# A graph and expert kernel: normalised rows split into fp16 halves in place and transposed by DMA

## Chip, cores and metric

The kernel runs on one core of one Trainium2 chip, in one launch. The metric is the device time in microseconds; below, a time is the median of the runs shown, and a trace is one execution taken by the hardware profiler.

## What is computed

1250 nodes with 512 features and 20000 directed edges. Rows are normalised, a graph layer gathers neighbours, and an expert layer with top-2 routing follows. The reference, cut:

```python
def _L0_gnn_ref(h, edge_index, W_self, b_self, W_neigh, b_neigh, ln_gamma, ln_beta):
    src, dst = edge_index[0], edge_index[1]
    msg = h[dst] @ W_neigh.T + b_neigh
    neigh = jax.ops.segment_sum(msg, src, num_segments=n) / deg[:, None]
    out = jax.nn.relu(h @ W_self.T + b_self + neigh)
    x = h + out
    return (x - mean) * jax.lax.rsqrt(var + LN_EPS) * ln_gamma + ln_beta
...
x = x + _L0_gnn_ref(_layernorm(x, axis=-1), edge_index, ...)
x = x + _L0_ffn_ref(_layernorm(x, axis=-1)[None], router_w, w1, b1, w2, b2)[0]
```

All is float32. The products are made from fp16 halves: a value a is scaled and written as hi + lo, and a product as hi*hi + hi*lo + lo*hi.

## The kernel before

The 1250 rows are ten tiles of 125 rows. The first stage (lines 615 to 642 on TensorE) runs over tiles t. For each it makes h @ W_neigh (into p_G) and h @ W_self (into p_S): `h_times`, four chunks of 128 features times three fp16 products of 512 columns, and one matmul for the bias, 13 matmuls each. Around the products stand the counts: the edges are turned into a matrix of counts between nodes, in 28 quads (`count(m)`, line 549), each 16 small matmuls of one-hot rows and columns that VectorE makes (`one_hots`, line 865, two duos a quad, six slots). ScalarE copies a quad from PSUM into one of four staging slots (`stage_counts`, line 406), SP writes it to memory and, once all quads of a tile have landed, loads them back as `adj` (lines 287 to 298). The lists BEFORE and AFTER say how many quads stand between the two products of a tile, and behind the second. After that `neighbours(i)` multiplies `adj` with the messages, and router and experts follow.

The matmul wants h with features on the partitions. VectorE writes h_all[:, t] (`norm_x`, line 800); `turn_h(t)` (line 527) transposes it on TensorE in four pieces into PSUM bank p_T, between the two products of tile t - 1; ScalarE writes the high half hT_hi out of PSUM (`turned_high_h`, line 390), and VectorE the low half hT_lo (`turned_low_h`, line 810). There are two buffers, so a tile's halves are made one tile ahead. TensorE waits for hT_lo_done ahead of a tile's first product (line 616).

Every engine's order is written out by hand. SP's queue holds all loads in turn: dst, x tile 0, the neighbour weights, x 1, the self weights, x 2, the bias halves (after bias_done), the affine rows (after win_in), x 3 and 4, w1, router weights, x 5, w2, b1, x 6 to 9, src (lines 254 to 283); then the writes of counts and loads of adj. VectorE runs in each tile: the low half of the message, the turned low half, `norm_x` of the tile two ahead, one-hots, statistics of the tile three ahead. GpSimd makes the inverse deviations and adds the bias row to x.

## Time and profile before

| | us |
|---|---|
| median of 3 runs | 217.44 |
| lowest, highest | 217.16, 217.46 |
| span of the profiled execution, first to last instruction | 212.7 |

The profiled execution has no other time of its own than its span; the runs' device times lie 4.7 us above it. Busy time is a share over stages with different limits, so the page is read by stages: the start to about 13 us, the first stage to 110 us, the rest. The 40 slices of the page are 5.3 us each. Matmul spans overlap: a matmul of 512 columns is listed with 0.38 us and follows the one before by 0.22 us.

### The profile page before, as it was taken

Reading aid. Unit: us, or ns where it says so; the run is one execution under the profiler, and the core shown is the slowest. Engines: PE = TensorE matmul, PEld = TensorE weight load, DVE = VectorE, ACT = ScalarE, POOL = GpSimd, SP = SyncE. Lnnn points to the kernel's source line nnn. Section 1 sums busy time; section 2 is a strip of 40 time slices with the busy share of each in tenths; the row PEclk is TensorE's granted clock in tenths of the full one; section 3 lists DMA queues with packets and bytes.
Section 4 is the critical chain, followed back from the end, with each engine's and each line's share of the span. In section 5 each row is a group of like instructions: output and inputs, shape, how many; then the busy total and the mean of one; then the engine's idle time right before and its main releaser. Section 6 shows DMA issues by size and latency. Waiting matters only on the chain.

```text
span 212.7 us, 3388 instructions
## 1 busy us (share of the span) xinstructions
PE 196.6 (92%) x1187; PEld 135.6 (64%) x1187; DVE 160.3 (75%) x426; ACT 84.6 (40%) x168; POOL 47.8 (22%) x88
## 2 busy tenths in 40 slices
PE   5899999979999999999996999999999999989940
PEld 3755576656777767777664666686676776766720
DVE  2688999985769987999740567589489589988870
ACT  2263332342543333434320133247257347467700
POOL 3381434043005221920000031211211221240000
PEclk9999999988999999999999699999999999999995
DMA  4942453525423342434321000000010020103022
GB/s 136 302 147 100 158 189 121 166 48 126 101 66 92 85 116 45 113 82 100 79 69 59 0 0 5 0 0 3 0 41 7 7 61 33 48 5 94 25 84 89
DMA packets 20886, 15.97 MB, mean 75 GB/s; under 512 B 14771, under 2 KB 15533, under 8 KB 20868
## 3 DMA queue, kind: packets, MB, share of 16 engines
q1 hardware_dynamic: 20736, 15.50, 26.0%
q8 instruction: 10, 0.16, 0.3%
q0 software_dynamic: 96, 0.23, 0.3%
q14 instruction: 8, 0.07, 0.1%
q10 hardware_dynamic: 36, 0.01, 0.0%
HBM read 9.87 MB, written 5.86 MB: 74 GB/s over the span
## 4 chain that ended last, share of the span: by engine, by line
PE 58%; DMA 14%; SPq 8%; DVE 8%; ACT 3%; issue 3%; POOL 2%; DVEq 1%; ACTq 0%
PE p_A L558 10%; DMA counts<-count_stage 6%; PE p_A L520 6%; PE p_S L663 3%; PE p_S L664 3%; PE p_G L663 3%; SPq L257 3%; PE p_G L664 3%; DMA adj<-in_windows,start_u 3%; PE p_S L541 3%; PE p_S L542 3%; PE p_S L543 3%; PE p_G L541 2%; PE p_G L542 2%; PE p_G L543 2%
## 5 line engine op out<-in xcount | busy, mean ns | idle before, releaser
L558 PE MATMUL p_A<-hot_col,hot_row 128*120 128x125 f16 x220 | 29.6, 300 | 1.5 <-ACT count_stage L411 1.5
L558 PEld LDWEIGHTS p_A<-hot_col,hot_row 128*120 128x120 f16 x220 | 26.0, 199 | 5.4 <-issue 3.4
L871 DVE TENSOR_TENSOR hot_row<-iota,key_col 128x480 f16<-128x480 f16 x55 | 25.9, 470 | 4.7 <-PE p_A L558 4.7
L871 DVE TENSOR_TENSOR hot_col<-iota,key_col 128x500 f16<-128x500 f16 x55 | 26.8, 487 | 0.0
L359 POOL TENSOR_SCALAR ve<-squares 125x1 f32<-125x1 f32 x20 | 4.9, 246 | 78.8 <-ACT wn_hi L450 59.8
L411 ACT ACTIVATE count_stage<-p_A 120x500 f16<-120x500 f32 (+1 forms) x28 | 16.2, 579 | 15.3 <-PE p_A L558 9.8
L663 PE MATMUL p_G<-g_hi,adj 125*125 125x512 f16 x50 | 19.1, 382 | 1.6 <-DMA adj<-counts 1.6
L663 PE MATMUL p_S<-g_hi,adj 125*125 125x512 f16 x50 | 20.0, 400 | 0.0
L664 PE MATMUL p_S<-g_lo,adj 125*125 125x512 f16 x50 | 19.8, 396 | 0.0
L664 PE MATMUL p_G<-g_lo,adj 125*125 125x512 f16 x50 | 19.0, 379 | 0.0
L326 POOL TENSOR_SCALAR ve<-mv 125x1 f32<-125x1 f32 x10 | 5.1, 509 | 56.1 <-DVE mv L791 56.1
L450 ACT ACTIVATE wn_hi<-wn_raw,neg_mean 125x512 f32<-125x512 f32 x10 | 7.2, 720 | 25.2 <-DVE neg_mean L784 25.2
L541 PE MATMUL p_G<-wn_hi,hT 128*125 128x512 f16 x40 | 15.9, 398 | 0.0
L541 PE MATMUL p_S<-ws_hi,hT 128*125 128x512 f16 x40 | 15.7, 393 | 0.0
L542 PE MATMUL p_G<-wn_lo,hT 128*125 128x512 f16 x40 | 15.7, 392 | 0.0
L542 PE MATMUL p_S<-ws_lo,hT 128*125 128x512 f16 x40 | 15.7, 392 | 0.0
L543 PE MATMUL p_G<-wn_hi,hT 128*125 128x512 f16 x40 | 15.6, 391 | 0.0
L543 PE MATMUL p_S<-ws_hi,hT 128*125 128x512 f16 x40 | 15.5, 386 | 0.0
L424 ACT ACTIVATE s_all<-p_S 125x512 f32<-125x512 f32 x10 | 6.0, 598 | 22.3 <-PE p_S L547 22.3
L355 POOL TENSOR_TENSOR x_all<-x_all,bet 125x512 f32<-125x512 f32 x10 | 13.5, 1358 | 2.1 <-DVE h_all L784 2.1
L1034 DVE SCALAR_TENSOR_TENSOR x_all<-ws_raw,rstd,x_all 125x512 f32<-125x512 f32 x10 | 7.5, 751 | 6.3 <-POOL rstd L360 6.3
L417 ACT ACTIVATE g_hi<-p_G 125x512 f16<-125x512 f32 x10 | 5.9, 592 | 15.7 <-PE p_G L547 15.7
(157 smaller groups left out, 428.4 us busy)
## 6 DMA issues: line engine op xcount, KB each, us to landing
counts<-count_stage SPq DMA_DIRECT2D x27, 117.2 KB, 4.5
adj<-counts SPq DMA_DIRECT2D x10, 305.2 KB
x_all<-in_x SPq DMA_DIRECT2D x10, 250.0 KB
result<-s_all SPq DMA_DIRECT2D x10, 250.0 KB
wn_raw<-in_w_neigh_t SPq DMA_DIRECT2D x4, 256.0 KB, 5.7
ws_raw<-in_w_self_t SPq DMA_DIRECT2D x4, 256.0 KB, 8.9
w_raw<-in_w_t SPq DMA_DIRECT2D x2, 512.0 KB, 11.7
bet<-in_beta SPq DMA_DIRECT2D x1, 250.0 KB
```

The lines of the kernel that those rows point to most:

```text
L355: pool.tensor_tensor(x_all[:, t, :], x_all[:, t, :], bet[:, :], ALU.add).then_inc(xb_done, 1)
L411: act.activation(count_stage[:, m % STAGE_SLOTS, 0:cols], p_A[m % 2][0:HOT_ROWS, 0:cols], ACT.Copy)\
L450: act.activation(square[:, i % 2, :], of, ACT.Square, bias=neg_mean[:, i % 2, :], accum_out=to[:, i % 2, :]).then_inc(done, 1)
L520: ins = pe.matmul(bank_ap, a(k), b(k), start=(k == 0 and m == 0), stop=(k == n_chunks - 1 and m == len(pairs_) - 1 and bias_pair is None))
L541: pe.matmul(to, hT_hi[:, t % 2, k, :], w_hi[:, k, :], start=(k == 0), stop=False)
L542: pe.matmul(to, hT_hi[:, t % 2, k, :], w_lo[:, k, :], start=False, stop=False)
L543: pe.matmul(to, hT_lo[:, t % 2, k, :], w_hi[:, k, :], start=False, stop=False)
L558: ins = pe.matmul(p_A[m % 2][0:HOT_ROWS, PART * (g % 4):PART * (g % 4 + 1)], hot_row[:, duo % HOT_SLOTS, :, at], hot_col[:, duo % HOT_SLOT ...
L663: pe.matmul(p_N[i % 2][0:ROWS, :], adj[:, b, src_tile], g_hi[:, b, :], start=(b == 0), stop=False)
L664: ins = pe.matmul(p_N[i % 2][0:ROWS, :], adj[:, b, src_tile], g_lo[:, b, :], start=False, stop=(b == TILES - 1))
L871: ins = dve.tensor_tensor(hot[:, q, :, :], iota4[:, first:first + n, :], keys[:, kind:kind + 1, :].broadcast_to([128, n, 2 * WCHUNKS]), AL ...
L1034: dve.scalar_tensor_tensor(out=x_all[:, i, :], in0=centred[:, u, :], scalar=rstd1[:, u, :], in1=x_all[:, i, :], op0=ALU.mult, op1=ALU.add, ...
```

## The change

h is no longer transposed on TensorE. ScalarE writes the high half and VectorE the low half beside it, both from h_all, into `h_split` [128 rows, 3 slots, 2 halves, 512], of which the rows from 125 are cleared once (96 to 127 by a memset on VectorE, ahead of all). SP then issues one transposing DMA per tile (`turn_h` on SP), 128 rows by 1024 values, into `hT`, three slots of eight blocks of 128x128. TensorE waits for that transfer's semaphore ahead of a tile's first product, and has no transposes of h. The halves are made two tiles ahead: tile 0 to 2 at hand-written places in the start, tile t + 2 in the loop's tile t. On SP the first three transfers stand among the loads, the fourth ahead of the first counts write, and tile t's ahead of the write of the first quad behind tile t - 2. The diff, cut:

```diff
@@ -24,6 +24,7 @@
 STAGE_SLOTS = 4
+H_SLOTS = 3
@@ -125,9 +126,9 @@
         ve = sb("ve", [ROWS, 2, 1])
-        hT_flat = sb("hT", [128, 2 * 2 * KC * ROWS], f16)
-        hT_hi, hT_lo = [hT_flat[:, 2 * KC * ROWS * n:2 * KC * ROWS * (n + 1)].rearrange("p (u k n) -> p u k n", u=2, k=KC)
-                        for n in range(2)]
+        h_split = sb("h_split", [128, H_SLOTS, 2, DIM], f16)
+        hT_flat = sb("hT", [128, H_SLOTS * 2 * KC * 128], f16)
+        hT = hT_flat[:, :].rearrange("p (q k n) -> p q k n", q=H_SLOTS, k=2 * KC)
@@ -220,7 +221,8 @@
         var_done, rstd_done, h_done, xb_done = sem("var_done"), sem("rstd_done"), sem("h_done"), sem("xb_done")
-        hT_made, hT_hi_done, hT_lo_done = sem("hT_made"), sem("hT_hi_done"), sem("hT_lo_done")
+        split_cleared, h_hi_done, h_lo_done = sem("split_cleared"), sem("h_hi_done"), sem("h_lo_done")
+        hT_in = [sem(f"hT_in{q}") for q in range(H_SLOTS)]
         g_made, g_hi_done, g_lo_done = sem("g_made"), sem("g_hi_done"), sem("g_lo_done")
@@ -264,6 +266,15 @@
+            def turn_h(t):
+                q = t % H_SLOTS
+                sp.wait_ge(h_lo_done, t + 1)
+                if t >= H_SLOTS:
+                    sp.wait_ge(s_made, t - H_SLOTS + 1)
+                sp.dma_start_transpose(hT[:, q, :, :], h_split[:, q, :, :].rearrange("p a n -> p (a n)"))\
+                    .then_inc(hT_in[q], 16)
+
+            turn_h(0)
             sp.wait_ge(bias_done, 1)
@@ -271,11 +282,13 @@
                 sp.dma_start(to[:, :], row.partition_broadcast(ROWS)).then_inc(affine_in, 16)
+            turn_h(1)
             load_x(3)
...
             load_x(5)
+            turn_h(2)
             sp.dma_start(w2_raw[:, :, :], w2_t.rearrange("(k p) n -> p k n", p=128)).then_inc(w2_in, 16)
@@ -284,8 +297,12 @@
             tile = 0
+            turned = 3
             for m in range(QUADS):
                 groups = quad_groups(m)
+                while turned < TILES and m >= sum(BEFORE[:turned - 1]) + sum(AFTER[:turned - 2]):
+                    turn_h(turned)
+                    turned += 1
                 sp.wait_ge(counts_staged, m + 1)
@@ -387,13 +404,16 @@
-            def turned_high_h(t):
-                act.wait_ge(hT_made, t + 1)
-                if t >= 2:
-                    act.wait_ge(s_made, t - 1)
-                act.activation(hT_hi[:, t % 2, :, :], p_T[:, 0:KC * ROWS], ACT.Copy, scale=SH).then_inc(hT_hi_done, 1)
-
-            turned_high_h(0)
+            def high_h(t):
+                q = t % H_SLOTS
+                act.wait_ge(h_done, t + 1)
+                if t == 0:
+                    act.wait_ge(split_cleared, 1)
+                if t >= H_SLOTS:
+                    act.wait_ge(hT_in[q], 16 * (t // H_SLOTS))
+                act.activation(h_split[0:ROWS, q, 0, :], h_all[:, t, :], ACT.Copy, scale=SH).then_inc(h_hi_done, 1)
+
+            high_h(0)
             for raw, hi, arrived, ks in ((wn_raw, wn_hi, wn_in, range(2, KC)), (ws_raw, ws_hi, ws_in, range(KC))):
@@ -402,6 +422,7 @@
             act.activation(win[:, :, :], win_i.rearrange("p (a b) -> p a b", a=2), ACT.Copy).then_inc(win_f_done, 1)
+            high_h(1)
@@ -418,10 +439,12 @@
                     m += 1
-                if t + 1 < TILES:
-                    turned_high_h(t + 1)
+                if 1 <= t < TILES - 2:
+                    high_h(t + 2)
                 act.wait_ge(s_made, t + 1)
                 act.activation(s_all[:, t, :], p_S[0:ROWS, :], ACT.Copy, scale=1.0 / (SH * SW)).then_inc(s_done, 1)
+                if t == 0:
+                    high_h(2)
                 for _ in range(AFTER[t]):
@@ -524,23 +547,15 @@
-            def turn_h(t):
-                pe.wait_ge(h_done, t + 1)
-                if t >= 1:
-                    pe.wait_ge(hT_lo_done, t)
-                for k in range(KC):
-                    ins = pe.transpose(p_T[:, ROWS * k:ROWS * (k + 1)], h_all[:, t, 128 * k:128 * (k + 1)],
-                                       ident[0:ROWS, 0:ROWS])
-                ins.then_inc(hT_made, 1)
-
             def h_times(t, w_hi, w_lo, n, bank_, made, first_lo=None):
                 to = bank_[0:ROWS, :]
+                h_hi, h_lo = [hT[:, t % H_SLOTS, KC * a:KC * (a + 1), 0:ROWS] for a in range(2)]
                 for k in range(KC):
...
                         pe.wait_ge(w_lo_done, first_lo + k + 1)
-                    pe.matmul(to, hT_hi[:, t % 2, k, :], w_hi[:, k, :], start=(k == 0), stop=False)
-                    pe.matmul(to, hT_hi[:, t % 2, k, :], w_lo[:, k, :], start=False, stop=False)
-                    pe.matmul(to, hT_lo[:, t % 2, k, :], w_hi[:, k, :], start=False, stop=False)
+                    pe.matmul(to, h_hi[:, k, :], w_hi[:, k, :], start=(k == 0), stop=False)
+                    pe.matmul(to, h_hi[:, k, :], w_lo[:, k, :], start=False, stop=False)
+                    pe.matmul(to, h_lo[:, k, :], w_hi[:, k, :], start=False, stop=False)
                 if first_lo == 0:
@@ -609,11 +624,10 @@
-            turn_h(0)
             keep_warm(WARM[2])
...
             for t in range(TILES):
-                pe.wait_ge(hT_lo_done, t + 1)
+                pe.wait_ge(hT_in[t % H_SLOTS], 16 * (t // H_SLOTS + 1))
                 if t >= 1:
@@ -628,8 +642,6 @@
                     ins.then_inc(edges_turned, 1)
-                if t + 1 < TILES:
-                    turn_h(t + 1)
                 if t >= 1:
@@ -807,12 +819,14 @@
-            def turned_low_h(t):
-                dve.wait_ge(hT_hi_done, t + 1)
-                stt(hT_lo[:, t % 2, :, :].rearrange("p k n -> p (k n)"), p_T[:, 0:KC * ROWS], SH,
-                    hT_hi[:, t % 2, :, :].rearrange("p k n -> p (k n)"), ALU.mult, ALU.subtract).then_inc(hT_lo_done, 1)
-
-
+            def low_h(t):
+                q = t % H_SLOTS
+                dve.wait_ge(h_hi_done, t + 1)
+                stt(h_split[0:ROWS, q, 1, :], h_all[:, t, :], SH, h_split[0:ROWS, q, 0, :], ALU.mult, ALU.subtract)\
+                    .then_inc(h_lo_done, 1)
+
+
+            dve.memset(h_split[96:128, :, :, :].rearrange("p q a n -> p (q a n)").bitcast(u32), 0).then_inc(split_cleared, 1)
             dve.wait_ge(dst_in, 16)
@@ -834,7 +848,7 @@
             split_lo(wn_raw[:, 1, :], wn_hi[:, 1, :], wn_lo[:, 1, :], 1)
-            turned_low_h(0)
+            low_h(0)
             for k in range(2, KC):
@@ -892,29 +906,28 @@
                 split_lo(ws_raw[:, k, :], ws_hi[:, k, :], ws_lo[:, k, :], KC + k)
+            low_h(1)
             message_low(0)
-            turned_low_h(1)
             stats_x(2)
...
                 one_hots(duo)
+            low_h(2)
             stats_x(3)
...
                 message_low(t)
-                if t <= 2:
-                    turned_low_h(t + 1)
                 if t + 2 < TILES:
                     norm_x(t + 2)
-                if 2 < t < TILES - 1:
-                    turned_low_h(t + 1)
                 if t == 1:
...
                         duo += 1
+                if t + 2 < TILES:
+                    low_h(t + 2)
                 if t + 3 < TILES:
```

## Rows read from the trace of the kernel before

**Rows 1.** The page: part 1, and the DMA line of the slices.

```profile
PE 196.6 (92%) x1187; PEld 135.6 (64%) x1187; DVE 160.3 (75%) x426; ACT 84.6 (40%) x168; POOL 47.8 (22%) x88
...
DMA  4942453525423342434321000000010020103022
```

**Rows 2.** Windows: busy us of each engine (count), granted clock, DMA share, GB/s.

```profile
45.00:64.00 19.00, 18.22 (x100) 13.09 (x101) 13.12 (x34) 9.18 (x16) 2.18 (x4) 0.91 0.37 86
46.00:48.00 2.00, 2.00 (x13) 1.81 (x13) 1.54 (x4) 1.75 (x5) 0.00 (x0) 0.59 0.13 22
64.00:107.00 43.00, 43.00 (x252) 30.64 (x251) 38.73 (x79) 15.68 (x28) 12.38 (x12) 1.00 0.37 88
83.08:93.47 10.39, 10.39 (x64) 7.56 (x62) 10.36 (x17) 4.02 (x7) 6.83 (x6) 1.00 0.37 80
```

**Rows 3.** The chain that ended last: start us, us, what.

```profile
17.89 0.34 SPq L257
...
34.76 10.29 DMA counts<-count_stage
...
46.96 0.83 PE p_T L532 x4
...
49.50 0.42 PE p_S L542
...
57.86 0.43 PE p_T L532 x4
...
103.83 0.22 PE p_G L541
```

**Rows 4.** Timeline of TensorE's matmuls: start us, us, engine line operation.

```profile
13.10 0.63 PE L541 MATMUL p_G<-wn_hi,hT 128*125 128x512 f16 x1
...
30.31 0.40 PE L541 MATMUL p_G<-wn_hi,hT 128*125 128x512 f16 x1
...
39.98 0.43 PE L541 MATMUL p_G<-wn_hi,hT 128*125 128x512 f16 x1
...
45.78 1.18 PE L558 MATMUL p_A<-hot_col,hot_row 128*120 128x125 f16 x8 [1.54 <-ACT count_stage L411]
...
53.63 0.40 PE L541 MATMUL p_G<-wn_hi,hT 128*125 128x512 f16 x1
```

**Rows 5.** Timeline of VectorE.

```profile
11.09 0.67 DVE L787 SCALAR_TENSOR_TENSOR wn_lo<-wn_raw,wn_hi 128x512 f16<-128x512 f32 x1
...
26.00 0.40 DVE L871 TENSOR_TENSOR hot_col<-iota,key_col 128x500 f16<-128x500 f16 x1
...
96.21 0.40 DVE L871 TENSOR_TENSOR hot_row<-iota,key_col 128x480 f16<-128x480 f16 x1
```

**Rows 6.** Landing times of DMAs: counts writes to 60 us, w1 and w2, counts after 60.

```profile
DMA to landing us min/median/max: 3.2/5.9/10.3
...
DMA to landing us min/median/max: 11.4/11.7/12.0
...
DMA to landing us min/median/max: 2.6/3.8/5.8
```

**Rows 7.** Groups by line, engine, operation and shape: busy us, mean ns, idle before.

```profile
L532 PE MATMUL p_T<-ident,h_all 125*128 125x125 f32 x40 | 7.0, 303 | 0.0
...
L787 DVE SCALAR_TENSOR_TENSOR hT<-p_T,hT 128x500 f16<-128x500 f32 x10 | 6.7, 674 | 2.4 <-ACT hT L394 2.4
...
L787 DVE SCALAR_TENSOR_TENSOR wn_lo<-wn_raw,wn_hi 128x512 f16<-128x512 f32 x4 | 2.6, 680 | 0.0
```

**Rows 8.** Windows on transfers alone: share and GB/s are the last two columns.

```profile
6.00:8.00 2.00, 1.90 (x7) 1.07 (x7) 1.58 (x3) 1.07 (x2) 0.53 (x1) 1.00 1.05 385
108.50:109.00 0.50, 0.50 (x4) 0.29 (x3) 0.47 (x2) 0.00 (x0) 0.00 (x0) 1.00 0.76 184
109.00:109.50 0.50, 0.50 (x4) 0.34 (x3) 0.50 (x1) 0.00 (x0) 0.00 (x0) 1.00 0.40 80
113.50:114.00 0.50, 0.50 (x4) 0.28 (x3) 0.00 (x0) 0.00 (x0) 0.00 (x0) 1.00 0.32 115
```


## The prediction

> **What bounds the kernel now.** I read the page first [rows 1], then busy times by stretch [rows 2], then the chain in order of time [rows 3], then the two timelines on which it turns [rows 4, 5]. The page shows TensorE at 196.6 of 212.7 us. The stretches show where that is a limit. From 64 to 107 us (tiles 5 to 9 of the first stage) TensorE is busy all the time, and VectorE 38.7 of 43 us. From 45 to 64 it is busy 18.22 of 19 us. In that stage the chain runs over TensorE's matmuls, and it includes the transposes of h, for example 0.43 us at 57.86 [rows 3]. An instruction taken out of TensorE there moves the end.
>
> Before 46 us the chain is another. It goes along the DMA-issuing queue of SP (loads of affine rows, x and later weights, from 17.2), and then through one transfer: the first counts write, issued at 34.76, lands after 10.29 us [rows 3]. That is no property of the write: over all writes up to 60 us the landing takes 3.2 at least and 5.9 at the median, after that 2.6 to 5.8 [rows 6]. It is queued behind the x loads, and ScalarE can't reuse its staging slot until it has landed. TensorE waits 1.54 us for that before 45.78 [rows 4], and afterwards runs slow: the granted clock is 0.59 from 46 to 48 us [rows 2], the four transposes take 0.83 in place of 0.43, and matmuls of 512 columns come every 0.43 in place of 0.22 us until 49.9 [rows 3, 4].
>
> **What is removed.** Ten times four transposes with 40 weight loads [rows 7]. They overlap (303 ns each, 7.0 us busy), so their price is read from the chain: 0.43 us a tile at full clock, 0.83 in tile 3. If nothing else moved, nine tiles inside the stage would give 8 x 0.43 + 0.83 = 4.3 us. That is the most that can be won.
>
> **What is swapped.** ScalarE reads h rather than PSUM, 125x512 for 128x500 values; it is busy 9.18 of the 19 us from 45 to 64 [rows 2], so a few hundredths of a microsecond cost nothing. It now also waits for tile t - 3's transfer before it overwrites the slot, with counts queued behind; that transfer was read by TensorE a tile earlier. VectorE's low half is 674 ns now and 680 ns for the same operation out of SBUF [rows 7]: nothing. Its memset of the pad rows runs ahead of 3.27 us, where VectorE has not begun; I price it at nothing, and at most at its length if it ran into the first load. VectorE also loses its waits for ScalarE's half of h, 2.4 us in all [rows 7], and works up to two tiles ahead, so I expect no new stall. The thinnest cover is tile 7's stretch 83.08 to 93.47: VectorE is busy 10.36 of 10.39 us [rows 2]. Were it the bound in the later tiles, the gain there would vanish (a rival below).
>
> **What is added: ten transfers.** Each turns 128 rows by 1024 fp16 (256 KB) into 128x8x128. No transfer of this kind is in the trace. From below: a plain load of 256 KB over all engines at the 385 GB/s of 6 to 8 us [rows 8] occupies them for 0.68 us. From above: the last counts write is 240 pieces of 250 bytes; its part of the DMA share is (0.76 - 0.33) x 0.5 + (0.40 - 0.31) x 0.5 us [rows 8], times 16 engines, some 4.2 engine-us, 17 ns a piece. If the turned rows move in 256 byte pieces, that is 64 per engine, 1.1 us; if in 32 byte pieces at the same price each, 8.9 us. A gain is excluded, since the bytes were not moved before. I take T = 1.1 us (nearest by size of piece) and keep 0.68 to 8.9. SP issues it in 0.3 to 2 us; the plain writes take 0.32.
>
> What hides them is the question, and it has a different answer in three places.
>
> *Steady state, tiles 4 to 9.* The new order puts the low half of tile t behind the one-hots that tile t - 1 needs first. In the old timeline that place is latest against its use for t = 9: right ahead of the one-hot at 96.21 [rows 5], and tile 9's products start at 103.83 [rows 3]. The distance is 7.6 us, less 0.7 for the low half. A counts write lands in 2.6 to 5.8 us there [rows 6]. So it is hidden; cost nothing, gain 0.43 a tile. SP stands in the wait with counts writes behind it: for t = 9 counts 21 and 22 are staged by 93.47, where tile 8 starts [rows 2], and the half is there at 96.9, so they go some 4 us later. Their slots are wanted four quads on, at the end of tile 8, about 102. Hidden as well. SP's second wait there (TensorE through with tile t - 3, whose slot is reused) has long been met.
>
> *The start.* h's low half of tile 0 is made by about 12.45 (after 11.09 + 0.67 and the operation itself [rows 5]). In place of products from 13.10 [rows 4] the transfer is queued behind x tiles 1 and 2. A load of 125 rows keeps the DMA share at 0.32, some five of sixteen engines [rows 8], and the page's slices show 0.4 until 16 us and 0.2 after it [rows 1]; I put the end of x tile 2 at 16.2. Landing at 17.5 to 18.5; I take 18.0. TensorE then idles and starts slow: 12 matmuls and the bias, some 5.0 us in place of 4.0, end 23.0 in place of 17.5. From there to tile 2's products, old distances without transposes: edge transposes and tile 0's second product 3.5, tile 1 both products and two quads 8.2: TensorE is ready for tile 2 at 34.9 (before: 30.31 [rows 4]).
>
> *Tiles 1 to 3: SP's queue and the backlog.* SP now stands still ahead of load x 3 until tile 1's halves are there (about 19.7; before it goes on at 17.9, right behind the affine rows [rows 3]), and ahead of the last weights until tile 2's (edge keys wait for TensorE's start: the old one-hots end at 26.4 [rows 5], now about 31). Up to then the engines have work: before, w1 lands at about 30 and w2 at 35.5 (issues at 18.7 and 23.5, landings of 11.4 and 12.0 us), the first counts write at 45.05 [rows 3, 6]. Each transposing transfer in the queue moves all behind it by T. Tile 2's lands ahead of w2, at 33 to 34.1 + 2T = 35.7: TensorE waits 0.8. The fourth (tile 3) is issued where the first counts write was, so it lands at 45.05, less 0.7 for the counts' own bytes, plus 3T: 44.35 + 3.3 = 47.7. Tile 3's products started at 39.98 [rows 4]. This is the step that decides. TensorE is ready for them at 35.7 + 9.67 - 0.43 = 44.9 and waits 2.8 us more.
>
> **The sum.** From tile 3's start to tile 4's it was 53.63 - 39.98 = 13.65 us [rows 4], with 1.54 of wait and 0.83 of transposes. Without them 11.28. Slow clock: old five matmuls at 0.43 after the wait; now, with 4.1 us of slowness right at the products, nine: + 4 x 0.21 = 0.85. Tile 4 starts at 47.7 + 11.28 + 0.85 = 59.8, in place of 53.63: + 6.2. Five transposes are left to win, - 2.15. Net + 4.05 us. All that follows (last counts, neighbours, router, experts) is unchanged. The trace's span is 212.7 and the median 217.44; the 4.7 us around the span stay. 217.44 + 4.05 = 221.5.
>
> The Trainium skill, "DMA: Bandwidth & Descriptors", section "Queues, rings and completion order", says that each DMA engine takes a queue's descriptors in ring order. The 10.29 us of the first counts write agree with it.
>
> The skill's "VectorE: DVE Perf Modes", section "The three transpose paths", speaks against the change: a 128x128 block of two-byte values takes 390 ns on TensorE and 1309 ns by DMA. Eight blocks one after another would be 10.5 us (an estimate from that page); that is beyond my upper bound from rows, and no row shows it.
>
> **Rivals.**
> 1. The transfers are dear (T of 3 us or more). For: nothing in the trace has their form, and small pieces are what they would be made of. Against: 250 byte pieces cost 17 ns. T = 3 adds 1.9 x 3 = 5.7: 227.2. With T = 5, 233. At 8.9 the engines are full (0.37 share of a tile now, 0.86 more), each tile is DMA bound, over 245. Chance 0.2.
> 2. Tile 3's transfer doesn't stand behind the x loads, or these are taken so much later than TensorE needs nothing from them. Then its landing is about 41, TensorE is not held there, and only the first counts write, 3T later (48.4), holds the sixth quad: restart at 49.0 in place of 45.78. That is + 3.2 - 0.83 - 2.15: 217.7. Against it: all transfers of SP so far land in order. Chance 0.15.
> 3. The other side, faster: the transfers cost the queue nothing (it has gaps that they fill) and tile 3's lands before TensorE is through with tile 2, by 44. TensorE then restarts at 45.78 as before and 0.83 + 5 x 0.43 = 3.0 is won: 214.4. It decides for faster when tile 4's products start before 55.8. For it: a load of 125 rows leaves eleven engines free [rows 8]. Against: a transfer of 128 rows needs the five full ones too. Chance 0.12.
> 4. VectorE becomes the bound in tiles 5 to 9: of 2.15 only some 0.4 remains: 223.3. Chance 0.05, within the range.
>
> **How the numbers follow.** My forecast has 0.48 (219.8 to 224.5, from T = 0.68 with a landing of 46.4 to T = 2). The range for 8 in 10 reaches down over rival 2 to 216.5 and up through T of about 4: 216.5 to 231. About 0.2% (0.43 us) is what a measurement can tell from no change. Faster has rival 3 and a part of rival 2: 0.17; within 0.2%: 0.09; slower: 0.74.
>
> **What would show it.** In the new trace: no transposes of h; the first product matmul at about 18 released by a DMA; a wait of some 3 us ahead of tile 3's first product, released by a DMA and followed by a granted clock below 0.7; the first counts write landing 3T later; no wait of TensorE on a transfer from tile 4 on, and tiles shorter by 0.43 each. What makes it wrong above all is T: its landing time in an idle stretch (tiles 5 to 8) tells it directly. A landing over 7 us there would bring back stalls at every tile.

## The result, and the profile after

| | before | after |
|---|---|---|
| median, us | 217.30 | 228.38 |
| lowest to highest, us | 215.07 to 217.46 | 227.23 to 230.83 |
| span of the profiled execution, us | 212.7 | 226.3 |
| ratio after to before, 95% interval | | 1.0546 (1.0461 to 1.0631) |

Medians and ranges hold every execution; ratios leave out those more than 1.5% above the fastest of the same kernel, here the one of 230.83 us.

The change costs 11.1 us by the medians and 13.6 by the spans of the two traced executions. The two differ by their bases: the traced execution of after took 228.05 us with a span of 226.3, so 1.75 us lie around a span there, not the 4.7 that I had taken for before. In all executions of the experiments it is 1.7 to 1.9 us. By that, the traced execution of before took some 214.5 us, about 3 less than its median (an estimate).

The page after, to be read against [rows 1] (busy time, then the slices of the granted clock and of the DMA engines, packets, and the median landing of counts writes):

```profile
PE 197.5 (87%) x1147; PEld 133.1 (59%) x1147; DVE 160.3 (71%) x427; ACT 85.7 (38%) x168; POOL 51.4 (23%) x88
...
PEclk9999996999999996999997559999999999999995
DMA  4973886996877689539432100000001011002022
...
DMA packets 31445, 18.57 MB, mean 82 GB/s; under 512 B 25331, under 2 KB 26093, under 8 KB 31428
...
counts<-count_stage SPq DMA_DIRECT2D x27, 117.2 KB, 6.5
```

TensorE has forty matmuls less and is as busy in microseconds as before; its share fell because it waits. The DMA engines' digits of the first stage went from 2 to 5 up to mostly 5 to 9. The small packets were 14771 before, so by the difference each transfer made some 1056.

TensorE's waits from 12 to 135 us (who, for what: us in all, times, longest); before, they were 1.6, 1.5 and 0.4 us:

```profile
PE p_G L675 <- DMA adj<-counts: 7.6, 2, 4.7
PE p_G L556 <- DMA hT<-h_split: 7.5, 3, 4.8
PE p_A L573 <- ACT count_stage L432: 0.7, 1, 0.7
```

SP's waits, after, from 37 to 125 us:

```profile
SPq L312 <- DMA counts<-count_stage: 39.4, 15, 5.3
SPq L307 <- ACT count_stage L432: 4.3, 10, 0.6
SPq L274 <- DVE h_split L799: 1.0, 1, 1.0
```

and before, from 34 to 112 us:

```profile
SPq L290 <- ACT count_stage L411: 38.6, 23, 4.1
SPq L295 <- DMA counts<-count_stage: 18.4, 9, 3.8
```

This pair is the finding. Before, SP spent 38.6 us waiting for ScalarE to give it a quad: it had time to spare. Now it waits 4.3 us in all for one, never longer than 0.6. It stands 39.4 us (before: 18.4) in the wait for counts writes to land (line 312, ahead of a load of adj), with quads staged and transfers due behind it. SP's queue has become the pace of the counts.

Two of SP's transfer issues, after (start us, us):

```profile
37.66 6.18 SPq L274 DMA_TRANSPOSE hT<-h_split  x1
...
80.71 4.10 SPq L274 DMA_TRANSPOSE hT<-h_split  x1
```

The chain of work that ended last, after, to be read against [rows 3]:

```profile
12.90 4.82 DMA hT<-h_split
...
37.66 10.57 DMA hT<-h_split
...
71.53 0.34 ACT count_stage L432
71.87 7.00 DMA counts<-count_stage
78.96 0.30 ACT count_stage L432
79.25 6.41 DMA counts<-count_stage
...
109.83 6.71 DMA counts<-count_stage
116.61 0.26 SPq L313
116.92 0.34 SPq L307
117.30 5.59 DMA counts<-count_stage
122.97 4.72 DMA adj<-counts
127.74 0.69 PE p_G L675
```

Up to 37.66 it is what I had described. From 71 us on, where the chain of before ran over TensorE's matmuls up to 107.4 us, it runs in great part over landings of counts writes of 6 to 7 us; before, they took 3.8 at the median and 5.8 at most [rows 6]. It ends with the last write, the last load of adj, and then the product.

Table 1 divides the span at four points of TensorE's timeline. "Last adj product" is the start of the last product that had to wait for adj (in brackets, for how long).

| Table 1, us | tile 4 begins | neighbours begin | last adj product | span |
|---|---|---|---|---|
| before | 53.63 | 110.30 | 116.01 (1.61) | 212.7 |
| after | 58.25 | 115.39 | 127.74 (4.66) | 226.3 |
| difference of the stretch | + 4.6 | + 0.5 | + 6.6 | + 1.9 |

### The profile page after: what moved, and what is told of

Its sections match the earlier page's. It is cut to its first block, busy times and chain, and to the rows that moved or that the text cites. A ratio compares the mean times of both kernels' runs of the same rounds, so it can differ in the third digit from the quotient of the medians.

```text
span 226.3 us, 3317 instructions
## 1 busy us (share of the span) xinstructions
PE 197.5 (87%) x1147; PEld 133.1 (59%) x1147; DVE 160.3 (71%) x427; ACT 85.7 (38%) x168; POOL 51.4 (23%) x88
## 4 chain that ended last, share of the span: by engine, by line
PE 54%; DMA 25%; DVE 9%; SPq 3%; ACT 2%; issue 2%; POOL 1%; DVEq 1%; ACTq 0%
DMA counts<-count_stage 14%; PE p_A L543 8%; DMA hT<-h_split 7%; PE p_A L573 6%; PE p_S L675 4%; PE p_S L676 4%; PE p_G L675 3%; PE p_G L556 3%; PE p_G L676 3%; PE p_G L557 3%; PE p_G L558 3%; PE p_R L543 3%; DMA x_all<-in_x 2%; PE p_D L543 2%; DMA adj<-counts 2%; PE p_T L685 2%
## 5 line engine op out<-in xcount | busy, mean ns | idle before, releaser
L675 PE MATMUL p_G<-g_hi,adj 125*125 125x512 f16 x50 | 19.7, 394 | 7.6 <-DMA adj<-counts 7.6
L885 DVE TENSOR_TENSOR hot_col<-iota,key_col 128x500 f16<-128x500 f16 x55 | 25.8, 468 | 0.0
L556 PE MATMUL p_G<-wn_hi,hT 128*125 128x512 f16 x40 | 17.9, 448 | 7.5 <-DMA hT<-h_split 7.5
L557 PE MATMUL p_G<-wn_lo,hT 128*125 128x512 f16 x40 | 17.0, 425 | 0.0
L558 PE MATMUL p_G<-wn_hi,hT 128*125 128x512 f16 x40 | 16.9, 423 | 0.0
L556 PE MATMUL p_S<-ws_hi,hT 128*125 128x512 f16 x40 | 15.3, 384 | 0.0
L558 PE MATMUL p_S<-ws_hi,hT 128*125 128x512 f16 x40 | 15.1, 379 | 0.0
L557 PE MATMUL p_S<-ws_lo,hT 128*125 128x512 f16 x40 | 15.1, 379 | 0.0
L372 POOL TENSOR_TENSOR x_all<-x_all,bet 125x512 f32<-125x512 f32 x10 | 14.5, 1460 | 2.4 <-DVE h_all L796 2.4
L675 PEld LDWEIGHTS p_G<-g_hi,adj 125*125 125x125 f16 x50 | 6.9, 139 | 12.5 <-DMA adj<-counts 8.8
L556 PEld LDWEIGHTS p_G<-wn_hi,hT 128*125 128x125 f16 x40 | 6.3, 158 | 12.3 <-DMA hT<-h_split 8.8
L377 POOL TENSOR_TENSOR rstd<-ve,minus_half 125x1 f32<-125x1 f32 x20 | 12.2, 612 | 1.7
```

What stands on the lines that cost most here:

```text
L372: pool.tensor_tensor(x_all[:, t, :], x_all[:, t, :], bet[:, :], ALU.add).then_inc(xb_done, 1)
L377: pool.tensor_tensor(r[:, i % 2, :], v_e[:, i % 2, :], minus_half[:, 0:1], ALU.pow).then_inc(rstd_sem, 1)
L556: pe.matmul(to, h_hi[:, k, :], w_hi[:, k, :], start=(k == 0), stop=False)
L557: pe.matmul(to, h_hi[:, k, :], w_lo[:, k, :], start=False, stop=False)
L558: pe.matmul(to, h_lo[:, k, :], w_hi[:, k, :], start=False, stop=False)
L675: pe.matmul(p_N[i % 2][0:ROWS, :], adj[:, b, src_tile], g_hi[:, b, :], start=(b == 0), stop=False)
```

## The experiments

Each ratio is against the kernel before, run on the same chip at the same time; there its median was 214.5, 214.4, 214.7 and 217.1 us for the four groups e1 to e4, e5 to e8, e9 to e12 and e13 to e15. Table 2 has all runs. The traced executions of e10 (its longest, 224.96 us) and e7 (215.37 us) lie above their medians.

| Table 2 | tile 4, us | neighbours | last adj product | span | median, us | ratio (95%) |
|---|---|---|---|---|---|---|
| e1_first_four | 57.79 | 112.32 | 120.38 (3.96) | 220.1 | 221.56 | 1.029 (1.021 to 1.037) |
| e2_last_six | 52.02 | 107.08 | 119.21 (4.62) | 218.0 | 219.78 | 1.023 (1.016 to 1.029) |
| e3_none | 52.90 | 107.42 | 116.47 (4.95) | 215.6 | 216.05 | 1.008 (1.005 to 1.012) |
| e4_scalar_queue | 61.63 | 116.39 | 124.30 (3.82) | 222.6 | 224.67 | 1.048 (1.041 to 1.055) |
| e5_none_free_sp | 53.25 | 107.77 | 114.85 (2.99) | 213.1 | 214.78 | 1.001 (0.996 to 1.006) |
| e6_before_wide | 49.12 | 105.77 | 110.46 (0.59) | 205.8 | 207.79 | 0.970 (0.961 to 0.979) |
| e7_after_wide | 51.61 | 106.13 | 114.39 (4.16) | 213.6 | 214.82 | 0.993 (0.986 to 1.000) |
| e8_scalar_wide | 62.30 | 116.95 | 121.60 (0.55) | 217.0 | 219.36 | 1.024 (1.012 to 1.036) |
| e9_free_wide | 49.72 | 104.24 | no wait | 203.5 | 205.27 | 0.957 (0.950 to 0.965) |
| e10_after_adj_wide | 59.57 | 114.09 | 123.05 (3.48) | 223.2 | 221.16 | 1.030 (1.021 to 1.038) |
| e11_after_x_wide | 51.73 | 106.26 | 117.09 (5.04) | 216.9 | 217.57 | 1.014 (1.006 to 1.021) |
| e12_after_wide_late | 51.41 | 105.94 | no wait | 205.3 | 207.36 | 0.967 (0.958 to 0.977) |
| e13_after_late | 63.29 | 129.46 | 135.40 (1.84) | 230.8 | 232.40 | 1.073 (1.064 to 1.081) |
| e14_wide_late_pe0 | 49.80 | 104.32 | 110.06 (1.63) | 205.4 | 207.63 | 0.956 (0.948 to 0.965) |
| e15_before_wide_again | 49.62 | 106.27 | 110.96 (0.60) | 206.3 | 208.33 | 0.961 (0.954 to 0.967) |

### Which transfers cost: e1, e2, e3, e4

In e1 to e3 only some of the transfers are issued; SP's waits for halves stay. The products of a tile that isn't turned multiply what lies in hT: in e1 older halves, in e2 and e3 (and e5 and e9 below) zeros, for which GpSimd clears hT once. The edit of e1 (in e2 the list is 4 to 9, in e3 it is empty), cut:

```diff
+TURNED = [0, 1, 2, 3]
...
-                sp.dma_start_transpose(hT[:, q, :, :], ...)
+                if t in TURNED:
+                    sp.dma_start_transpose(hT[:, q, :, :], ...)
```

> The changed kernel, but only tiles 0 to 3 are turned; tiles 4 to 9 make their halves and multiply with what lies in hT, so the part left out is six transposing transfers and the waits for them. Theory Q (most of the loss is made from tile 4 on, where the transfers stand in SP's queue between counts writes and loads of adj): tile 4's products start at 58.3 in the trace as in the changed kernel, the later tiles are shorter than before by 0.43 us each, time some 219.5 (before + 2 to 3). Rival S (the start is what costs, the later transfers are hidden as I forecast): the time stays at 226 or more.

> The complement: tiles 0 to 3 are not turned (hT is cleared by GpSimd at the start, halves are still made), tiles 4 to 9 are. Left out: four transfers and their waits. Theory Q: tile 4's products start at about 53, some 1 us ahead of before, and still the counts queue falls behind, 222 to 225. Rival S: 214 to 216, since the start's loss is gone.

> No transfer at all: TensorE neither transposes h nor waits for a transfer, everything else as in the changed kernel (halves made, hT cleared once). Left out: all ten transfers. Both theories: this is the most that taking the transposes off TensorE can give, 213.0 (before - 4.3) if VectorE keeps up; if VectorE is the bound in the later tiles, 215 or more.

In e4 the same transfers stand in ScalarE's queue and not in SP's: tile 0's behind the high halves of the neighbour weights, tile 1's behind its own high half, tile t + 2's at the end of the loop's tile t. Cut:

```diff
-            turn_h(0)
...
+                if raw is wn_raw:
+                    turn_h(0)
...
             high_h(1)
+            turn_h(1)
...
+                if t + 2 < TILES:
+                    turn_h(t + 2)
```

> The changed kernel with all ten transposing transfers issued by ScalarE (after its stage of counts in each tile) in place of SP. Same bytes, same engines, another queue. Theory Q: SP no longer stands in front of VectorE's halves and of its own full queue; counts writes land in 4 to 5 us at the median in place of 6.7, and the time falls to 217 to 221. Rival E (the DMA engines' time itself is the price, wherever it is issued): no more than 2 us are won, 226 or more.

Measured, by differences of the ratios times 214.5 us: the first four transfers cost 4.4 us (e1 less e3), the last six 3.1 (e2 less e3), all ten 9.9 (after less e3); by the spans it is 4.5, 2.4 and 10.7. So both parts cost, and neither theory Q nor rival S held whole. Some 2.4 us (3.8 by the spans) seem to come only with both; one ratio is known to 0.4 to 0.9%, 1 to 2 us, so this remainder is not clear of the noise. And e3, with no transfer at all and forty matmuls less, is not faster than before but 0.8% slower. I had not foreseen that.

The windows from 66 to 104 us (busy time and count of PE, PEld, DVE, ACT, POOL, then granted clock, DMA share, GB/s) show what the transfers occupy. After:

```profile
66.00:104.00 38.00, 37.27 (x209) 26.13 (x208) 33.77 (x74) 13.69 (x26) 13.28 (x12) 0.96 0.80 102
```

e3_none:

```profile
66.00:104.00 38.00, 38.00 (x219) 26.75 (x218) 35.69 (x73) 14.50 (x26) 10.65 (x10) 1.00 0.37 86
```

Four transfers are issued there, the last at 101.94, so its end lies outside. (0.80 - 0.37) x 38 us = 16.3 us with all sixteen engines taken, some 4.1 us for each. My price was T = 1.1.

e4 leaves SP alone, and its transfers occupy the engines nearly as much (share 0.72 in that window). From tile 4 to the last adj product it takes 124.30 - 61.63 = 62.7 us, as before (62.4); after takes 69.5. SP again waits for ScalarE, 43.6 us from 37 to 125, and 24.0 for landings. But its start is worse: tile 1's product waits 6.32 us for its transfer, which now stands in ScalarE's own order. As a whole e4 has 1.048, where theory Q had 217 to 221 us: by its number it is rival E. Only the stretch behind tile 4 says that the steady part pays for the place in SP's queue and not for the traffic alone; that is read from one trace, and e12 below tests it with another edit.

### Is a gain there at all: e5, e9

e5 is e3 without SP's waits for halves (nothing of the change is left on SP; VectorE and ScalarE still make the halves in the new order). e9 is the same with the shorter loads of the next section.

```diff
             def turn_h(t):
                 q = t % H_SLOTS
-                sp.wait_ge(h_lo_done, t + 1)
-                if t >= H_SLOTS:
-                    sp.wait_ge(s_made, t - H_SLOTS + 1)
```

> e3_none (no transfer at all), and SP doesn't wait for the halves or for s_made either: the SP queue is that of the kernel before. Left out: the ten transfers and their waits. Theory W (in e3_none SP's waits for VectorE's halves delay the last counts writes, the adj loads behind them and so the end): adj loads issue 2 to 4 us earlier than in e3_none at the end, the last one by 109, the wait of 4.95 us ahead of the last adj product shrinks to about 2, time 0.985 to 0.99 of before. Rival V (VectorE or the chain of counts itself holds the end): as e3_none, 1.005 to 1.01 of before.

> e5_none_free_sp (transposes gone from TensorE, ten transfers and all their waits left out) with the loads of 125 rows cut into 120 and 5. It is the most that taking the transposes off TensorE can give once the loads are wide. Theory E (the end of the first stage is set by the chain last counts write, adj load, last adj product, and this chain follows VectorE's last one-hots more than TensorE): stage products end about 2.5 us before e6_before_wide's 105.8, but the last adj product gains under 1.5 us; time within 1 us of e6_before_wide (0.965 to 0.975 of before). Rival P (TensorE's 0.43 us a tile are all won once the tail is short): 4 us under e6_before_wide, 0.95.

Measured: 1.001 for e5; theory W had wanted 0.985 to 0.99. In this order of the work, taking the transposes off TensorE is worth nothing even when the transfers are free. The stage itself gains what I had written: tile 4 to the neighbours is 56.67 us before and 54.52 in e5, exactly the 2.15 of five transposes. The other 2.1 us, of tiles 0 to 3, are nearly lost at once: tile 4 begins at 53.25, before at 53.63. Tile 0 alone takes 9.70 us in place of 8.68 (12.58 to 22.28, before 13.10 to 21.78), with waits of 0.82 us for ScalarE and 0.38 for VectorE, where before had 0.40 for ScalarE. So the new order of the halves has a price of its own; another order was not tried.

The later gain is lost at the end. The last quad of counts, its write, and the last load of adj stand in the chain between tile 9's first product and the last adj product. Before:

```profile
107.45 0.39 ACT count_stage L411
...
107.86 3.48 DMA counts<-count_stage
...
111.42 4.54 DMA adj<-counts
```

and in e5:

```profile
104.93 0.39 ACT count_stage L437
...
105.33 4.78 DMA counts<-count_stage
...
110.19 4.62 DMA adj<-counts
...
114.85 0.67 PE L684 MATMUL p_G<-g_hi,adj 125*125 125x512 f16 x1 [2.99 <-DMA adj<-counts]
```

TensorE brings the last quad 2.5 us earlier. Its write lands 1.3 us slower (why is not shown), so the last adj product starts only 1.2 us earlier, after a wait of 2.99 us in place of 1.61. The windows behind it, of e5 and of before:

```profile
114.85:122.00 7.15, 7.15 (x40) 5.45 (x41) 2.48 (x8) 0.30 (x1) 0.00 (x0) 0.52 0.01 2
...
116.00:123.00 7.00, 6.99 (x47) 4.91 (x48) 2.98 (x9) 0.81 (x2) 0.74 (x2) 0.76 0.00 0
```

The granted clock is 0.52 there, and 0.76 before. The rest of the span is 98.3 in place of 96.7 us, and the gain is gone.

Against e5, e3 shows the cost of SP's waits for VectorE's half alone: 1.008 to 1.001, about 1.6 us (the intervals just overlap), with 6.8 us in four waits in SP's queue. Its chain runs over VectorE's one-hots up to tile 9's low half, and a counts write goes out only behind that:

```profile
94.64 0.62 DVE h_split L811
...
95.27 2.86 DMA counts<-count_stage
```

In e9, where the loads are short, transposes, transfers and their waits are gone too: 205.27 us against e6's 207.79, 2.5 us less, between what rival P (4 us) and theory E (within 1) had. Its ratio is 0.957, that of the same base 0.970 in e6 and 0.961 in e15, so in ratios the difference is not clear. The neighbours begin 1.5 us earlier, and TensorE no longer waits for adj: here the stage's gain reaches the end in part.

### The loads of 125 rows: e6, e7, e8, e10, e11

A load of 125 rows moves over some five engines [rows 8]. Cut in 120 and 5 rows, most of it can spread wider.

```diff
-                sp.dma_start(x_all[:, t, :], x[t * ROWS:(t + 1) * ROWS, :]).then_inc(x_in[t], 16)
+                for a, b in ((0, 120), (120, ROWS)):
+                    sp.dma_start(x_all[a:b, t, :], x[t * ROWS + a:t * ROWS + b, :]).then_inc(x_in[t], 16)
```

In the same way the affine rows and adj; waits 32 for 16 (64 for 32). e6 is that in the kernel before, e7 in the changed one, e8 in e4; e10 has only adj cut, e11 only x and the affine rows.

> The kernel before, with each load of 125 rows (x, beta, gamma, adj) cut into 120 and 5 rows, so that more than five DMA engines share it. No transposing transfer in it. If the backlog of five engines is what makes the first counts write land after 10.3 us, that write lands in 3 to 5 us, TensorE's 1.5 us wait at 45.8 and the slow clock behind it go, the last adj load takes 2 us less: 0.97 to 0.985 of before. If the engine count doesn't follow from the rows: 1.00.

> The changed kernel with the same cut of the loads. Theory B (a transposing transfer runs on all 16 engines and ends only when the five that are behind with x or adj loads reach it, so the loads of 125 rows are half of its price): the counts writes' median landing falls from 6.7 to 4 to 5 us, tile 3 no longer waits, time 1.00 to 1.02 of before. Rival Q (SP's issue order and waits alone): no more than 3 us gained, 1.035 to 1.05.

> e4_scalar_queue (transfers issued by ScalarE) with the same cut of the loads. If order on SP and the five engines' backlog are the two halves of the price, both are gone: 0.98 to 1.00 of before, and the steady tiles shorter by 0.43 us each. Still not below e6_before_wide by more than 2 us, since tile 0's first product waits for its transfer until 16 to 17 us.

> The changed kernel, only the adj loads cut into 120 and 5 rows. Theory B says that a turned tile right behind an adj load waits for its five engines and keeps the counts write behind it waiting: the start stays as in the changed kernel (tile 4's products at 58), the last adj product comes 5 to 7 us earlier, median landing of counts near 5 us; time 1.015 to 1.03 of before.

> The complement: the changed kernel, only the x, beta and gamma loads cut. Theory B: tile 4's products start at 51 to 52 as in e7_after_wide, TensorE doesn't wait for the transfers of tiles 2 and 3, but from there SP falls behind as in e2_last_six; last adj product at 119 to 121, time 1.015 to 1.03 of before. If the start alone were the matter: 1.00.

Measured: the kernel before gains 3.0% by it (e6), the changed one 6% (1.055 to 0.993), more than theory B of e7 had. x and the affine rows alone give 4.1 points (e11), adj alone 2.5 (e10); as both expectations had it, the first repairs the start (tile 4 at 51.73) and the second doesn't (59.57). Landings of counts writes from 30 to 60 us in e6, against 3.2, 5.9 and 10.3 before [rows 6]:

```profile
DMA to landing us min/median/max: 2.6/3.3/4.0
```

So the 10.29 us of the first counts write was the backlog of these loads. Landings of the transfers, after:

```profile
DMA to landing us min/median/max: 4.1/6.0/10.6
```

e7_after_wide:

```profile
DMA to landing us min/median/max: 3.1/3.2/5.7
```

With the loads cut, a transfer lands in 3.1 to 3.2 us where nothing stands ahead. In e7 tile 4 begins at 51.61 in place of 58.25, 2 us ahead of before and 2.5 behind e6 (49.12), which has the same loads. What stays is the end: its last adj product still waits 4.16 us, and SP still waits 13.7 us for VectorE's halves (five waits, 5.0 at the longest). e8 missed its 0.98 to 1.00 by far (1.024): from tile 4 to the last adj product it takes 59.3 us, less than e6 (61.3), but tile 1's product waits 9.69 us for its transfer in ScalarE's queue.

The Trainium skill, "DMA: Bandwidth & Descriptors", section "Why a DMA increments its semaphore by 16 and not by 1", says that a copy issued from SP uses the largest number of engines, at most 16, that divides its row count: 5 for 125, 15 for 120. The traces agree: the last load of adj has a share of 0.32 and 115 GB/s before [rows 8], and in e6 a share of 0.79 and 280 GB/s:

```profile
109.00:109.50 0.50, 0.50 (x5) 0.27 (x2) 0.00 (x0) 0.00 (x0) 0.00 (x0) 1.00 0.79 280
```

### SP's order: e12, e13, e14, e15

e12 is e7 with the transfers of tiles 4 to 9 two counts writes later in SP's queue, so that the half is there when SP comes to it; e13 is the same edit alone, with the loads of 125 rows.

```diff
-                while turned < TILES and m >= sum(BEFORE[:turned - 1]) + sum(AFTER[:turned - 2]):
+                while turned < TILES and m >= sum(BEFORE[:turned - 1]) + sum(AFTER[:turned - 2]) + (2 if turned > 3 else 0):
```

e14 is e12 with tile 0 transposed by TensorE, as in the kernel before; e15 is e6 again, beside it.

> e7_after_wide, but SP issues the transfers of tiles 4 to 9 two counts writes later, when VectorE's half is nearly always there. Same work. Theory W (SP's wait for VectorE's half ahead of counts writes costs at the end): SP's wait for halves falls from 13.7 us to under 8, last adj load 1 to 2 us earlier, ratio 0.985 in place of 0.993. If tile 9's products now wait for their transfer (needed at 99.5, landing at 98 to 100) it may lose the same again.

> The changed kernel with its loads of 125 rows as they were; only SyncE's transfers of tiles 4 to 9 stand two counts writes later in its queue. Theory A (an in-order queue: what the steady part loses is chiefly SyncE's wait for VectorE's half, behind which the counts traffic queues): tile 4 to the last product on adj falls from 69.5 us to about 65, and the ratio from 1.055 to about 1.035. Theory B (the wait for the half matters only once the loads are short; with loads of 125 rows the transfers meet the counts traffic on the five loaded engines wherever they are put): tile 4 to the last adj product stays at 68 us or more and the ratio at 1.05 or above.

> Loads of 120 and 5 rows, the transfers of tiles 4 to 9 two counts writes later, and tile 0 transposed by TensorE as before, so that its first product waits for no transfer (3.17 us of wait in the version with all ten transfers). Theory A (the start's shift is carried to the end whole): tile 0 begins at about 12.5 us in place of 14.87, and the ratio falls from 0.967 to about 0.957. Theory B (tile 0's work on TensorE, ScalarE and VectorE delays tile 1 and the first counts write, and the first tiles' order catches up anyway): tile 4 begins within 0.7 us of 51.41 and the ratio stays at 0.965 to 0.97.

> The kernel before with loads of 120 and 5 rows, again, beside the two versions with late transfers on one chip: 0.970 once more by both theories. It is the mark that the version with tile 0 on TensorE has to pass: if the transposes by DMA are worth anything once the loads are short and the transfers late, that version is below this one by about 1% (theory A), else equal (theory B).

Measured: e12 takes 7.5 us off e7 by the medians of all executions, 6.3 by the executions that count in the ratios (medians 213.46 and 207.18), and 2.6 points by the ratios; 0.985 was expected, 0.967 came. TensorE no longer waits for adj, and SP's waits from 37 to 125 us look like those before the change, with none for a half:

```profile
SPq L309 <- ACT count_stage L435: 21.4, 14, 3.6
SPq L314 <- DMA counts<-count_stage: 18.3, 12, 2.8
```

The same edit alone (e13) makes the changed kernel worse, 1.073. SP has time again (13.4 us of waits for ScalarE, where after had 4.3), but TensorE pays; its waits from 37 to 130 us:

```profile
PE p_G L556 <- DMA hT<-h_split: 14.2, 7, 4.7
```

So theory A of e13 fell, and B's bounds held (72.1 us from tile 4 to the last adj product, 1.073) but not for its whole reason. It did matter where the transfer stood: with landings of 6.4 us at the median (transfers), two writes later is too late for the product, and two writes earlier, as in after, holds up the counts. With landings of 3.9 (e12) there is a place that does neither.

e14 begins tile 4 1.6 us ahead of e12, and the neighbours too (104.32 to 105.94). Both theories missed something: the shift came through the whole stage, as A said, and at the end it was gone, as B said. The last adj load goes out at 106.79 (e12: 106.49), TensorE waits 1.63 us, and the spans are 205.4 and 205.3. The ratio of 0.956 is the number of A, but the base of this group was 2.4 us longer than that of e12 (e15, the same kernel as e6, has 0.961 in place of 0.970 for that reason); in microseconds e14 is where e12 was, 207.63 to 207.36. e15 beside it has 208.33, 0.3% more and not 1% as A wanted, and the intervals overlap. So the transposes by DMA in the best form tried are not measurably better than TensorE's. e6 (or e15), e12 and e14 all beat both kernels, and what does it is the cut of the loads.

## Why the prediction missed

It had 221.5 us, + 4.05; measured were 228.38, + 11.1. The time lies within the widest range that I gave (216.5 to 231), but above that of my own path (219.8 to 224.5). The sign, and the order of the steps up to tile 4, are borne out; the sum is not. The step that failed is the steady state, "SP stands in the wait with counts writes behind it ... Hidden as well", and with it "All that follows ... is unchanged": from tile 4 to the last adj product the forecast had 2.15 us less than before, and measured were 7.1 more (69.5 for 62.4). Step by step, against Table 1:

**What bounds the kernel.** "An instruction taken out of TensorE there moves the end" holds only as far as the last quad of counts, which e5 has 2.5 us earlier; the end did not move. I had followed the chain to 103.83 [rows 3] and not read on, through the last counts write and the last load of adj, to TensorE's wait of 1.6 us for adj at 116.01.

**What is swapped.** I put the new order of the halves at nothing. In e5, which has no transfer, it makes tile 0 1.0 us longer in spite of the transposes gone.

**The start.** Forecast 18.0 for tile 0's product, measured 17.77:

```profile
17.77 0.69 PE L556 MATMUL p_G<-wn_hi,hT 128*125 128x512 f16 x1 [4.79 <-DMA hT<-h_split]
...
36.25 0.69 PE L556 MATMUL p_G<-wn_hi,hT 128*125 128x512 f16 x1 [1.50 <-DMA hT<-h_split]
...
48.27 0.43 PE L556 MATMUL p_G<-wn_hi,hT 128*125 128x512 f16 x1 [1.21 <-DMA hT<-h_split]
```

Tile 2: 35.7 forecast, 36.25 measured. Tile 3: 47.7 forecast, 48.27 measured, by the transfer of 10.57 us. Its wait is 1.21 and not 2.8 us: behind tile 2's wait the granted clock was 0.60 from 36 to 40 us, and TensorE was itself later (47.06 in place of 44.9). Tile 4: 59.8 forecast, 58.25 measured. Tile 3 took 9.98 us and not 12.13, since the clock was whole from 48 to 52 us, where the sum had nine matmuls at the slow pace (9 x 0.21 = 1.9 us). The term was + 6.2 and measured + 4.6: the mechanism is right, the slow clock was sized too dear. That loads of 125 rows are what tile 3's transfer waited for is shown by e7 and e11: with those of x and the affine rows cut, TensorE doesn't wait there.

**Steady state, tiles 4 to 9.** "So it is hidden; cost nothing, gain 0.43 a tile" is right about the transfer and wrong about the sum. TensorE indeed waits for no transfer there (its three waits are in tiles 0, 2 and 3). But 2.15 was to be won and 0.5 was lost: 0.7 of wait for a staging slot at 86.38, and the slow clock behind it (0.66 from 86 to 91 us). "Hidden as well" failed by this: I had put the cover of a write against its staging slot, and not against adj; and I had counted SP's wait for the half and left out what the transfer does to the landings. Counts writes landed in 2.6 to 5.8 us [rows 6], and I used that number for after:

```profile
DMA to landing us min/median/max: 4.3/6.7/8.2
```

is the same view after, from 60 to 125 us. SP waits for these landings ahead of each load of adj, in order, so they are paid in its queue.

**T.** 1.1 us was worked out as engine time of 1024 pieces by 17 ns, and it was used as the whole effect. As a price of the pieces it was nearly right: in e7 six of the ten transfers have no piece above 0.2 us, and their 1024 pieces take 22.1 us together, 1.4 us if sixteen engines share them. Measured in after are some 4.1 us of all engines. In e12, with the loads cut, the window from 66 to 104 has

```profile
66.00:104.00 38.00, 38.00 (x217) 26.52 (x215) 35.12 (x74) 14.44 (x26) 9.42 (x9) 1.00 0.59 115
```

and e6 has 0.38 there; (0.59 - 0.38) x 38 = 8.0 us for three transfers and the end of a fourth, so 2.0 to 2.7 each. Rival 1 (T of 3 or more, 227.2) is nearest in time and had 0.2. Its reason was pieces that are dear in themselves, and for that nothing speaks: in the packets of after's trace nearly all of the 1024 pieces of a transfer take some 18 ns each, and in most transfers about fifteen take 1 to 6 us. I read these as the engines that are ready waiting for those behind with a load of 125 rows. That cutting the loads brings landings and occupation down agrees with it; the waiting itself was not isolated, so it is argued and not shown.

**All that follows is unchanged.** This is the largest missing term (T and SP's waits are its causes, not terms beside it): + 6.6 us up to the last adj product, and + 1.9 behind it, from a granted clock of 0.50:

```profile
127.70:134.70 7.00, 6.96 (x39) 5.33 (x40) 2.27 (x8) 0.09 (x1) 0.00 (x0) 0.50 0.00 0
```

**The other rivals.** Rival 2 (tile 3's transfer not behind the x loads) and rival 3 (gaps in the queue) fell with the 10.57 us. Rival 3's mark (faster if tile 4 begins before 55.8) was itself wrong: in e2, e3 and e5 tile 4 begins at 52.0 to 53.3, and none is faster. Rival 4 (VectorE the bound of TensorE) did not come: TensorE was busy all of its 38 us in e1 and e3. But SP had to wait for VectorE's halves, and by that way VectorE did hold up the end of e3.

**The price per block.** The Trainium skill, "VectorE: DVE Perf Modes", section "The three transpose paths", has 1309 ns for one block by DMA. My estimate from it, 10.5 us for eight, did not come: eight blocks in one transfer land in 3.1 us where nothing stands ahead (e7). That it has TensorE cheaper (390 ns) agrees with after, which is slower than before, and no run here has DMA measurably ahead.

What stays open: whether the long pieces are that wait, which would take a kernel with nothing but one transfer behind one load of 125 rows.

## What to carry to other kernels

Before pricing a DMA that goes into an in-order queue, ask how much time that queue has to spare (its waits for work, here 38.6 us) and who waits for the landings behind it, and read the chain to the end of the stage: a wait of 1.6 us for a load at the stage's end says that savings on the engine ahead of it may be lost on the way, as in e5. A load that keeps few engines busy is paid by what is queued behind it: with 125 rows cut into 120 and 5 the longest landing of a counts write in the kernel before fell from 10.3 to 4.3 us and the kernel became 3% faster; in the changed kernel the median landing of a transposing transfer fell from 6.0 to 3.2 us. And the right place of a transfer in a queue depends on how long it takes to land: the same move gained 2.6 points with short landings and cost 1.8 with long ones.

## What the hardware showed that I had not expected

- SP's issue of one transposing transfer takes 1.23 us at least, and 6.18, 4.10 and 4.07 us for three of the ten in after; with the loads cut (e7) none takes more than 1.38. That the queue is full in the long ones is my reading, not shown. A plain counts write takes 0.32.
- A transposing transfer of 256 KB makes about 1056 packets. Alone it lands in 3.1 us and takes 1.4 us of all sixteen engines (e7, 22.1 us of pieces); it takes some 4.1 when loads of 125 rows are about (after), 2.0 to 2.7 when they are cut and counts writes are about (e12).
- Two waits of TensorE close together, 2.90 us before 121.96 and 4.66 before 127.74, go with a granted clock of 0.50, the lower of the two levels (1.2 of 2.4 GHz), from the first of them until 7 us behind the second.
